# Warm-ups, transposes as multiplications, fillers and the copies of x1 in a recommendation tower on eight Trainium2 cores

## The chip, the cores and the metric

The kernel runs on all 8 cores of one Trainium2 chip. Each core works on its own 128 of the 1024 samples and exchanges nothing with the others. The metric is the device time in microseconds of the slowest core; lower is better. A profiled execution records every instruction of each engine: TensorE (PE, with its weight loads as PEld), VectorE (DVE), ScalarE (ACT), GpSimd (POOL) and SyncE (SP), and the clock that TensorE was granted, as a share of 2.4 GHz (1.00 is 2.4 GHz, 0.50 is 1.2 GHz).

## What is computed

The reference gathers one row of 16 numbers from each of 24 tables, so e has shape samples x 24 x 16. Three layers of pairwise products follow (the first two are in the first half of the kernel, where this change is), and then a small dense network:

```python
def _cin_forward(X0, Ws):
    F_ = X0.shape[1]
    Xk = X0
    outs = []
    for W in Ws:
        H_prev = Xk.shape[1]
        Wr = W.reshape(F_, H_prev, W.shape[1])
        Xk = jnp.einsum('bfd,bhd,fho->bod', X0, Xk, Wr)
        outs.append(Xk.sum(axis=2))
    return jnp.concatenate(outs, axis=1)
...
h = jnp.concatenate([z, dense_ctx], axis=1)
h = jnp.maximum(h @ W_top1 + b_top1, 0.0)
h = jnp.maximum(h @ W_top2 + b_top2, 0.0)
y = h @ W_top3
```

## The kernel before

The program of each engine is written out by hand as a list in a block of its own, with semaphores between them; nothing reorders it, so an instruction that waits holds up everything behind it on its engine. On a core there are four chunks of 32 samples; a chunk with its 16 values of d is 512 columns, one bank of PSUM. Two chunks are a half, c = 0 or 1, and u = 0 or 1 is the chunk within the half.

**Gather and split.** POOL issues 24 indirect DMAs, one per table (L266). As the tables of a group of four arrive, DVE splits their float32 values into three bfloat16 parts (`split`, L575 to L581), and ACT writes a permuted copy for layer three. The last split ends at 35.3 us. While this goes on, TensorE is idle until the ninth of the twelve gather semaphores; then it runs WARM_UP = 20 matmuls whose result nobody reads (`keep_warm`, L327, into x1_ps).

**Transposes and copies.** `transpose_parts` (L336) turns the parts so that features lie on partitions: 16 transposes of 128 columns, one per d, in bfloat16 into two banks of x2_ps. The matmul's weights are the parts (96 columns), and the identity streams through. ACT copies the first bank to x0_parts (two instructions, L671), DVE the second (`copy_parts`, L586).

**Layer one.** It has two halves with three groups g each. For each group TensorE spreads the left factors into x2_ps (`spread_lefts`, L347, two matmuls), ACT copies them to SBUF (L671), TensorE spreads the partners into spread_ps (`spread_partners`, L357), DVE multiplies the two (`square`, L595), and TensorE multiplies by w0 into x1_ps (`layer1`, L366). Left banks and partner banks alternate between two. After the third group of a half, x1 is copied twice into SBUF for both chunks: ACT takes u = 0 and DVE u = 1 (`copy_x1`, L601 on DVE), each in two instructions of 64 partitions.

**Layer two.** For a pair of feature tiles q, a half c and a chunk u, TensorE spreads x0 over the partitions (`spread_tiles`, L376, two matmuls), then DVE multiplies by x1 (`product`, L610), or, for q = 4 and 5, ACT copies the spread tile from x1_ps to SBUF (L671) and POOL multiplies there (L289). TensorE multiplies by w1 and sums in x2_ps (`layer2`, L411). A call `layer2(c, q, a)` needs both chunks of the product (c, q). The float32 matmuls of layers one and two appear in the trace as two records each. There are two slots of spread_ps, so the spread of the next product waits for the product before the last one. `PAIR_ORDER` says in which order the pairs of a half are summed. The pool spreads use x1_ps, so the first of them waits until both chunks of x1 of half 1 are copied.

**Layer three and the dense network** (L420 to L560) follow: a part for half 0 is woven into layer two, the part for half 1 and the dense network form the tail.

## Time and profile before

Three runs took 114.73, 115.07 and 115.25 us (median 115.07). The profiled execution took 115.23 us, of which the instructions of its slowest core span 113.4 us; 1.8 us lie around that span.

| core 0 of the profiled execution | busy us | share of the span |
|---|---|---|
| PE | 75.6 | 67% |
| PEld (beside PE) | 28.2 | 25% |
| DVE | 40.0 | 35% |
| ACT | 28.8 | 25% |
| POOL | 53.6 | 47% |

The spans of the eight cores go from 107.1 to 113.4 us, and their mean granted clock from 0.952 to 0.878. The chain of work that ended last has 55% of the span on PE, 18% issue, 10% on DVE and 10% on POOL; 24% of the span is `layer2` alone. In the table by slices, a digit is the busy share of one fortieth of the span in tenths; the line PEclk gives the granted clock in the same way. A busy PE in these views is a PE with a matmul in flight, which is not the same as one that streams columns all the time, and the last 0.17 us of a matmul record overlap the next one.

### The profile page before, as it was taken

How to read it: one execution, taken by the hardware profiler on the slowest of the kernel's cores; microseconds unless marked ns; L12 is line 12 of the kernel's file. 1: busy time of each engine (PE TensorE's matmuls, PEld its weight loads, DVE VectorE, ACT ScalarE, POOL GpSimd, SP SyncE). 2: the span in 40 equal slices, each digit the busy share in tenths (PEclk: the TensorE clock that was granted, in tenths of full speed). 3: DMA queues.
4: the chain of work that ended last, by engine and by line, in shares of the span. 5: the costliest groups of instructions: out<-in, count | busy, mean ns of one | idle time of the engine just before them, and what ended most of it. 6: DMA issues, size and time to landing. Idle time of an engine off the chain costs nothing.

```text
span 113.4 us, 1053 instructions; the slowest of 8 cores (107.1 to 113.4 us)
## 1 busy us (share of the span) xinstructions
PE 75.6 (67%) x384; PEld 28.2 (25%) x384; DVE 40.0 (35%) x74; ACT 28.8 (25%) x55; POOL 53.6 (47%) x47
## 2 busy tenths in 40 slices
PE   0000000004984799999954896999999999978892
PEld 0000000001334621212210111111222452836890
DVE  0053221120202226349849344440757535003021
ACT  4000111010101355248030333213544221025122
POOL 1777777776760064000000458689999992000000
PEclk9999999999999755599999555555999999999999
DMA  3899910000001500000000000000000000000000
GB/s 31 190 220 230 289 16 6 9 6 6 6 9 69 64 6 0 0 3 0 0 6 0 0 0 0 0 0 0 0 0 0 6 0 0 3 3 0 6 0 0
DMA packets 5704, 3.35 MB, mean 30 GB/s; under 512 B 3425, under 2 KB 5234, under 8 KB 5698
## 3 DMA queue, kind: packets, MB, share of 16 engines
q1 hardware_dynamic: 4928, 3.08, 11.6%
q0 software_dynamic: 768, 0.20, 2.1%
q8 instruction: 3, 0.05, 0.2%
q14 instruction: 3, 0.02, 0.1%
q10 hardware_dynamic: 2, 0.00, 0.0%
HBM read 3.08 MB, written 0.20 MB: 29 GB/s over the span
## 4 chain that ended last, share of the span: by engine, by line
PE 55%; issue 18%; DVE 10%; POOL 10%; DMA 3%; ACT 2%; DVEq 0%
PE x_ps L411 24%; POOL embedded L266 10%; PE spread_ps L376 5%; PE x_ps L366 5%; DVE products L610 3%; PE x_ps L347 3%; PE spread_ps L357 3%; PE x_ps L336 3%; PE x_ps L445 3%; DMA embedded<-in_tbl,ids_sb 2%; PE x_ps L376 2%; DVE x_twice L601 2%; DMA ids_sb<-in_ids 1%; DVE squares L595 1%; PE spread_ps L554 1%
## 5 line engine op out<-in xcount | busy, mean ns | idle before, releaser
L289 POOL TENSOR_TENSOR pool_products<-pool_spread,x_twice 128x1024 f32<-128x1024 f32 x8 | 18.7, 2350 | 23.4 <-ACT pool_spread L671 23.4
L266 POOL DMA_INDIRECT embedded<-in_tbl,ids_sb x24 | 23.4, 974 | 9.2 <-issue 7.0
L610 DVE TENSOR_TENSOR products<-spread_ps,x_twice 128x1024 f32<-128x1024 f32 x16 | 19.5, 1224 | 20.0 <-PE spread_ps L376 19.8
L327 PE MATMUL x_ps<-select_tile,ident_bf 128*128 128x512 bf16 x20 | 6.6, 507 | 27.0 <-DMA embedded<-in_tbl,ids_sb 27.0
L411 PE MATMUL x_ps<-products,w_sb 128*64 128x512 f32 x64 | 20.5, 727 | 2.8 <-DVE products L610 2.8
L671 ACT ACTIVATE pool_spread<-x_ps 128x1024 f32<-128x1024 f32 x8 | 8.2, 1023 | 19.3 <-PE x_ps L376 19.3
L327 PEld LDWEIGHTS x_ps<-select_tile,ident_bf 128*128 128x128 bf16 x20 | 2.4, 123 | 30.8 <-issue 29.8
L411 PE MATMUL x_ps<-pool_products,w_sb 128*64 128x512 f32 x32 | 9.9, 714 | 0.0
L595 DVE TENSOR_TENSOR squares<-squares,spread_ps 112x1024 f32<-112x1024 f32 (+2 forms) x6 | 7.2, 1219 | 6.8 <-PE spread_ps L357 4.4
L279 POOL TENSOR_TENSOR block_x<-grouped_x,mask 128x1536 f32<-128x1536 f32 x2 | 5.7, 2834 | 7.5 <-DMA grouped_x<-x_groups 7.5
L671 ACT ACTIVATE squares<-x_ps 112x512 f32<-112x512 f32 (+2 forms) x12 | 6.5, 592 | 7.5 <-PE x_ps L347 7.4
L575 DVE CAST embedded_parts<-embedded 128x64 bf16<-128x64 f32 x6 | 1.2, 195 | 20.2 <-DMA embedded<-in_tbl,ids_sb 17.2
L671 ACT ACTIVATE embedded_df<-embedded 128x64 f32<-128x64 f32 x6 | 2.2, 360 | 23.5 <-DMA embedded<-in_tbl,ids_sb 20.1
L366 PE MATMUL x_ps<-squares,w_sb 112*64 112x512 f32 (+2 forms) x24 | 7.7, 723 | 0.3 <-DVE squares L595 0.3
L376 PE MATMUL spread_ps<-x_parts,select_tile 32*128 32x512 bf16 x32 | 6.9, 438 | 0.0
L411 PEld LDWEIGHTS x_ps<-products,w_sb 128*64 128x64 f32 x64 | 4.5, 153 | 9.5 <-issue 5.8
L376 PE MATMUL x_ps<-x_parts,select_tile 32*128 32x512 bf16 x16 | 5.7, 523 | 1.5 <-DVE x_twice L601 1.5
L347 PE MATMUL x_ps<-x_parts,select_left 96*128 96x512 bf16 x12 | 5.5, 545 | 0.3 <-ACT squares L671 0.3
L376 PEld LDWEIGHTS spread_ps<-x_parts,select_tile 32*128 32x128 bf16 x32 | 1.5, 93 | 15.3 <-issue 11.3
L357 PE MATMUL spread_ps<-x_parts,select_partner 96*128 96x512 bf16 x12 | 4.9, 503 | 0.6 <-DVE x_parts L586 0.6
L336 PE MATMUL x_ps<-ident_bf,embedded_parts 128*96 128x128 bf16 x16 | 3.1, 347 | 1.8 <-DVE embedded_parts L581 1.8
L445 PE MATMUL x_ps<-inter,w_sb 128*64 128x64 f32 x48 | 3.1, 222 | 0.6 <-ACT inter L671 0.6
(74 smaller groups left out, 70.8 us busy)
## 6 DMA issues: line engine op xcount, KB each, us to landing
top_sb<-in_top SPq DMA_DIRECT2D x1, 512.0 KB
w_sb<-in_w SPq DMA_DIRECT2D x5, 96.0 KB
select_f_sb<-in_select_f SPq DMA_DIRECT2D x1, 448.0 KB
embedded<-in_tbl,ids_sb POOLq DMA_INDIRECT x24
w_sb<-in_w SPq DMA_DIRECT2D x1, 384.0 KB
top_z<-in_top SPq DMA_DIRECT2D x1, 256.0 KB
select_g_sb<-in_select_g SPq DMA_DIRECT2D x1, 192.0 KB
x_groups<-embedded_df SPq DMA_DIRECT2D x1, 192.0 KB
```

The source lines that it names most:

```text
L266: nc.gpsimd.indirect_dma_start(out=embedded[:, f, :], out_offset=None, in_=tables[f], in_offset=bass.IndirectOffsetOnAxis(ap=ids_sb[:, f:f ...
L289: nc.gpsimd.tensor_tensor(pool_products[:, n % POOL_RING], pool_spread[:, n], x1_twice[:, c, u].unsqueeze(1).broadcast_to([P, 2, BANK]), A ...
L327: nc.tensor.matmul(x1_ps[:, 0], ident_bf16[:], select_tile[:].rearrange("p f h -> p (f h)")[:, 0:BANK], start=True, stop=True)
L336: mm = nc.tensor.transpose(parts_banks[0:X0_ROWS, bank, n * P:(n + 1) * P], embedded_parts[:, :, :, d].rearrange("p j r -> p (j r)"), iden ...
L347: nc.tensor.matmul(left_banks[n % 2], select_left[0:X0_ROWS, g, :], x0_parts[0:X0_ROWS, k * BANK:(k + 1) * BANK], start=True, stop=True).t ...
L357: mm = nc.tensor.matmul(spread_ps[:, n % 2, u, :], select_partner[0:X0_ROWS, g, :], x0_parts[0:X0_ROWS, k * BANK:(k + 1) * BANK], start=Tr ...
L366: mm = nc.tensor.matmul(x1_ps[u * HIDDEN:(u + 1) * HIDDEN, c, :], w0_sb[0:rows, g, :], squares[0:rows, g, (2 * c + u) * BANK:(2 * c + u + ...
L376: mm = nc.tensor.matmul(to[:, a, :], select_tile[rows, 2 * t:2 * t + 2, :].rearrange("p f h -> p (f h)"), x0_parts[rows, k * BANK:(k + 1) ...
L411: mm = nc.tensor.matmul(x2_ps[u * HIDDEN:(u + 1) * HIDDEN, c, :], w1_sb[:, t % 2, t // 2, :], of_q[:, a, :], start=(q == order[0] and a == ...
L595: nc.vector.tensor_tensor(at, at, spread_ps[rows, n % 2].rearrange("p u n -> p (u n)"), ALU.mult).then_inc(squares_made, 1)
L610: nc.vector.tensor_tensor(products[:, n % RING], slot_of(c, q, u), x1_twice[:, c, u].unsqueeze(1).broadcast_to([P, 2, BANK]), ALU.mult).th ...
L671: return nc.scalar.activation(dst, src, ACT.Copy)
```

## The change

Eight more warm-ups are run (28). The transposes become ordinary matmuls with the same weights, whose streamed operand is the identity two or three times side by side: the first and second of the four d of a bank write 384 columns, the third 256 and the fourth 128, and what is written beyond a matmul's own 128 columns is overwritten by the next ones. The result is float32 and fills four banks (those of spread_ps) in place of two. ACT copies banks 0 and 2, one instruction each, DVE bank 1 in one and bank 3 in two halves. Seven filler matmuls are put into TensorE's list: three behind the transposes, two before the left spreads of the second group and two before those of the third. The left spreads of the first group now stand ahead of its partners and wait for half of bank 3 only. ACT makes all eight copies of x1, after the last left copy of layer one; DVE makes none. In layer two, pair 3 of half 0 is summed ahead of pair 4, and two pool spreads and two DVE spreads stand elsewhere.

```diff
-WARM_UP = 20
+WARM_UP = 28
+COPIES = 3
-PAIR_ORDER = ((0, 1, 2, 4, 3, 5), (0, 4, 1, 2, 5, 3))
+PAIR_ORDER = ((0, 1, 2, 3, 4, 5), (0, 4, 1, 2, 5, 3))
...
-        parts_banks = x2_ps[:].bitcast(BF16)
+        parts_banks = spread_ps[:].rearrange("p a u n -> p (a u) n")
...
                 for d in range(DIM):
-                    bank, n = divmod(d, HALF_D)
-                    mm = nc.tensor.transpose(parts_banks[0:X0_ROWS, bank, n * P:(n + 1) * P],
-                                             embedded_parts[:, :, :, d].rearrange("p j r -> p (j r)"), ident_bf16[:])
-                    if n == HALF_D - 1:
+                    bank, n = divmod(d, PARTS_D)
+                    copies = min(COPIES, PARTS_D - n)
+                    mm = nc.tensor.matmul(parts_banks[0:X0_ROWS, bank, n * P:(n + copies) * P],
+                                          embedded_parts[:, :, :, d].rearrange("p j r -> p (j r)"),
+                                          ident_bf16[:, 0:copies].rearrange("p n m -> p (n m)"), start=True, stop=True)
+                    if n == PARTS_D - 1:
                         mm.then_inc(parts_transposed, 1)
...
             transpose_parts()
-            for copied in parts_copied[0:2]:
-                pe.wait_ge(copied, 1)
-            spread_partners(0, 0)
+            keep_warm(3)
+            pe.wait_ge(parts_copied[0], 2)
+            pe.wait_ge(parts_copied[1], 1)
             pe.wait_ge(parts_copied[2], 1)
             spread_lefts(0, 0)
+            spread_partners(0, 0)
+            keep_warm(2)
             spread_lefts(0, 1)
+            pe.wait_ge(parts_copied[3], 1)
             spread_partners(0, 1)
+            keep_warm(2)
...
-            layer2(0, 4, 0)
             spread_for_pool(4)
-            layer2(0, 4, 1)
+            layer2(0, 3, 0)
             spread_for_dve(1, 0, 0)
             spread_for_pool(5)
-            layer2(0, 3, 0)
+            layer2(0, 3, 1)
             spread_for_dve(1, 0, 1)
             spread_for_pool(6)
-            layer2(0, 3, 1)
+            layer2(0, 4, 0)
             spread_for_dve(1, 1, 0)
+            spread_for_pool(7)
+            layer2(0, 4, 1)
+            spread_for_dve(1, 1, 1)
...
-            for g in range(L1_GROUPS):
-                square(0, g)
-            square(1, 0)
-            copy_x1(0, 1)
-            square(1, 1)
-            square(1, 2)
-            product(0, 0, 0)
-            product(0, 0, 1)
-            product(0, 1, 0)
-            copy_x1(1, 1)
-            product(0, 1, 1)
-            for n in DVE_UNITS[4:]:
+            copy_parts(1, slice(0, CHUNKS)).then_inc(parts_copied[1], 1)
+            copy_parts(3, slice(0, 2)).then_inc(parts_copied[2], 1)
+            copy_parts(3, slice(2, 4)).then_inc(parts_copied[3], 1)
+            for c in range(PAIRS):
+                for g in range(L1_GROUPS):
+                    square(c, g)
+            for n in DVE_UNITS:
                 product(*n)
```

How the instructions stand shows at three places. In these rows the output is named ahead of the arrow and the inputs behind it, then the size of the output; x2 or x4 counts equal instructions in a row.

TensorE from the transposes to the first matmul of layer one, before:

```order
L336 MATMUL x2_ps<-ident_bf16,embedded_parts 96x128 x16
L357 MATMUL spread_ps<-x0_parts,select_partner 128x512 x2
L347 MATMUL x2_ps<-x0_parts,select_left 128x512 x4
L357 MATMUL spread_ps<-x0_parts,select_partner 128x512 x2
L347 MATMUL x2_ps<-x0_parts,select_left 128x512 x2
L366 MATMUL x1_ps<-squares,w0_sb 64x512 x2
```

The same place after, from the last four of the 16 matmuls with the repeated identity on:

```order
L339 MATMUL spread_ps<-ident_bf16,embedded_parts 96x384 x2
L339 MATMUL spread_ps<-ident_bf16,embedded_parts 96x256
L339 MATMUL spread_ps<-ident_bf16,embedded_parts 96x128
L329 MATMUL x1_ps<-select_tile,ident_bf16 128x512 x3
L351 MATMUL x2_ps<-x0_parts,select_left 128x512 x2
L361 MATMUL spread_ps<-x0_parts,select_partner 128x512 x2
L329 MATMUL x1_ps<-select_tile,ident_bf16 128x512 x2
L351 MATMUL x2_ps<-x0_parts,select_left 128x512 x2
L361 MATMUL spread_ps<-x0_parts,select_partner 128x512 x2
L329 MATMUL x1_ps<-select_tile,ident_bf16 128x512 x2
L351 MATMUL x2_ps<-x0_parts,select_left 128x512 x2
L370 MATMUL x1_ps<-squares,w0_sb 64x512 x2
```

The fillers (L329, into x1_ps) stand ahead of each left spread, the first left spread (x2_ps from select_left) has moved ahead of the first partner spread, and the lefts of the first two groups are no longer one run of four.

TensorE in layer two, from the second call for pair 2 of half 0, before (a spread into spread_ps is for DVE, one into x1_ps for POOL):

```order
L411 MATMUL x2_ps<-products,w1_sb 64x512 x2
L376 MATMUL spread_ps<-x0_parts,select_tile 128x512 x2
L411 MATMUL x2_ps<-pool_products,w1_sb 64x512 x2
L376 MATMUL x1_ps<-x0_parts,select_tile 128x512 x2
L411 MATMUL x2_ps<-pool_products,w1_sb 64x512 x2
L376 MATMUL spread_ps<-x0_parts,select_tile 128x512 x2
L376 MATMUL x1_ps<-x0_parts,select_tile 128x512 x2
L411 MATMUL x2_ps<-products,w1_sb 64x512 x2
```

The same place after:

```order
L415 MATMUL x2_ps<-products,w1_sb 64x512 x2
L380 MATMUL spread_ps<-x0_parts,select_tile 128x512 x2
L380 MATMUL x1_ps<-x0_parts,select_tile 128x512 x2
L415 MATMUL x2_ps<-products,w1_sb 64x512 x2
L380 MATMUL spread_ps<-x0_parts,select_tile 128x512 x2
L380 MATMUL x1_ps<-x0_parts,select_tile 128x512 x2
L415 MATMUL x2_ps<-products,w1_sb 64x512 x2
L380 MATMUL spread_ps<-x0_parts,select_tile 128x512 x2
L380 MATMUL x1_ps<-x0_parts,select_tile 128x512 x2
L415 MATMUL x2_ps<-pool_products,w1_sb 64x512 x2
```

The two calls on pool_products of pair 4 stood directly behind the spread of pair 3; now the two calls for pair 3 come first and those for pair 4 behind three more spreads.

DVE from the copies of the parts to the products, before:

```order
L586 COPY x0_parts<-x2_ps 96x2x256 x2
L595 TENSOR_TENSOR squares<-squares,spread_ps 112x1024
L595 TENSOR_TENSOR squares<-squares,spread_ps 128x1024
L595 TENSOR_TENSOR squares<-squares,spread_ps 96x1024
L595 TENSOR_TENSOR squares<-squares,spread_ps 112x1024
L601 COPY x1_twice<-x1_ps 64x512 x2
L595 TENSOR_TENSOR squares<-squares,spread_ps 128x1024
L595 TENSOR_TENSOR squares<-squares,spread_ps 96x1024
L610 TENSOR_TENSOR products<-spread_ps,x1_twice 128x1024 x3
L601 COPY x1_twice<-x1_ps 64x512 x2
L610 TENSOR_TENSOR products<-spread_ps,x1_twice 128x1024 x13
```

The same place after:

```order
L594 CAST x0_parts<-spread_ps 96x4x128
L594 CAST x0_parts<-spread_ps 96x2x128 x2
L603 TENSOR_TENSOR squares<-squares,spread_ps 112x1024
L603 TENSOR_TENSOR squares<-squares,spread_ps 128x1024
L603 TENSOR_TENSOR squares<-squares,spread_ps 96x1024
L603 TENSOR_TENSOR squares<-squares,spread_ps 112x1024
L603 TENSOR_TENSOR squares<-squares,spread_ps 128x1024
L603 TENSOR_TENSOR squares<-squares,spread_ps 96x1024
L612 TENSOR_TENSOR products<-spread_ps,x1_twice 128x1024 x16
```

The four copies of x1 (x1_twice) between the squares and between the products are gone from DVE; on ACT eight of them now stand in one run behind the last left copy.

## Rows read from the trace of the kernel before

**Rows 1.** Spans and mean granted TensorE clock by core.

```profile
core 0: 113.4 us, clock 0.879
...
core 7: 107.1 us, clock 0.952
```

**Rows 2.** Busy by stretch, core 0: from:to, length, engines (instructions), PEclk, DMA share, GB/s.

```profile
core 0: us, PE busy (x) PEld busy (x) DVE busy (x) ACT busy (x) POOL busy (x), PEclk, DMA share, GB/s
36.00:38.00 2.00, 2.00 (x13) 2.00 (x13) 0.00 (x0) 0.85 (x2) 0.00 (x0) 1.00 0.15 40
38.00:40.00 2.00, 1.39 (x6) 0.70 (x6) 0.75 (x2) 0.23 (x1) 0.00 (x0) 0.56 0.79 85
...
60.00:62.00 2.00, 0.63 (x4) 0.09 (x2) 1.94 (x3) 0.00 (x0) 0.00 (x0) 1.00 0.00 0
...
64.00:78.00 14.00, 13.10 (x38) 1.99 (x36) 4.90 (x4) 3.17 (x4) 10.75 (x6) 0.50 0.00 0
```

**Rows 3.** The same view of core 7.

```profile
60.00:62.00 2.00, 0.39 (x2) 0.12 (x2) 1.94 (x3) 0.50 (x1) 0.00 (x0) 1.00 0.00 0
```

**Rows 4.** Timeline of core 0: start, length, engine, line, operation, idle before and releaser.

```profile
27.43 0.15 PEld L327 LDWEIGHTS x_ps<-select_tile,ident_bf 128*128 128x128 bf16 x1 [0.27 <-issue]
...
35.50 3.11 PE L336 MATMUL x_ps<-ident_bf,embedded_parts 128*96 128x128 bf16 x16 [1.83 <-DVE embedded_parts L581]
...
38.64 0.75 DVE L586 COPY x_parts<-x_ps 96x512 bf16<-96x512 bf16 x2 [3.29 <-PE x_ps L336]
...
40.01 1.06 PE L347 MATMUL x_ps<-x_parts,select_left 96*128 96x512 bf16 x2
```

**Rows 5.** Timeline of core 3: the transposes.

```profile
35.59 3.06 PE L336 MATMUL x_ps<-ident_bf,embedded_parts 128*96 128x128 bf16 x16 [0.83 <-issue]
```

**Rows 6.** All instructions of line 336, core 0: durations in ns, first and last start.

```profile
L336 PE MATMUL x_ps<-ident_bf,embedded_parts x16: 342/343/393, 35.5 to 38.2; 128*96 128x128 bf16 x16
```

**Rows 7.** Timeline of core 0: one round of layer one at clock 1.00.

```profile
49.13 0.60 PE L357 MATMUL spread_ps<-x_parts,select_partner 96*128 96x512 bf16 x2
...
49.57 0.59 PE L347 MATMUL x_ps<-x_parts,select_left 96*128 96x512 bf16 x2
49.84 1.22 DVE L595 TENSOR_TENSOR squares<-squares,spread_ps 112x1024 f32<-112x1024 f32 x1 [1.51 <-PE spread_ps L357]
49.99 1.08 ACT L671 ACTIVATE squares<-x_ps 128x512 f32<-128x512 f32 x2 [1.43 <-PE x_ps L347]
...
51.11 0.60 PE L357 MATMUL spread_ps<-x_parts,select_partner 96*128 96x512 bf16 x2
```

**Rows 8.** Timeline of core 0: the copies of x1 and the first products.

```profile
55.40 2.36 DVE L610 TENSOR_TENSOR products<-spread_ps,x_twice 128x1024 f32<-128x1024 f32 x2 [0.37 <-PE spread_ps L376]
...
56.62 1.20 ACT L671 ACTIVATE x_twice<-x_ps 64x512 f32<-64x512 f32 x2 [3.10 <-PE x_ps L366]
57.90 1.08 PE L411 MATMUL x_ps<-products,w_sb 128*64 128x512 f32 x4 [1.32 <-DVE products L610]
...
62.16 0.61 PE L376 MATMUL x_ps<-x_parts,select_tile 32*128 32x512 bf16 x2 [1.53 <-DVE x_twice L601]
...
101.40 1.03 ACT L671 ACTIVATE x<-x_ps 128x256 f32<-128x256 f32 x2 [3.22 <-PE x_ps L411]
```

**Rows 9.** Timeline of core 7: PE in layer two, and ACT behind its end.

```profile
56.81 1.08 PE L411 MATMUL x_ps<-products,w_sb 128*64 128x512 f32 x4 [1.32 <-DVE products L610]
...
61.07 0.39 PE L376 MATMUL x_ps<-x_parts,select_tile 32*128 32x512 bf16 x2 [1.53 <-DVE x_twice L601]
...
62.23 1.08 PE L411 MATMUL x_ps<-products,w_sb 128*64 128x512 f32 x4 [0.77 <-DVE products L610]
...
66.50 1.08 PE L411 MATMUL x_ps<-products,w_sb 128*64 128x512 f32 x4 [1.10 <-DVE products L610]
...
82.40 1.08 PE L411 MATMUL x_ps<-pool_products,w_sb 128*64 128x512 f32 x4 [1.30 <-POOL pool_products L289]
...
95.00 1.03 ACT L671 ACTIVATE x<-x_ps 128x256 f32<-128x256 f32 x2 [3.22 <-PE x_ps L411]
```

More of the change, by code:

```diff
@@ L51 @@
 X0_ROWS = PAIR_ROWS * QUAD_PAIRS
-HALF_D = DIM // 2
+PARTS_D = BANK // P
 GROUP_OF = (0, 0, 1, 0, 1, 2)
@@ L130, in dlrm_cin_tower @@
         ident = sb("ident", [P, P])
-        ident_bf16 = sb("ident_bf16", [P, P], BF16)
+        ident_bf16 = sb("ident_bf16", [P, COPIES, P], BF16)
         select_f_sb = sb("select_f_sb", [P, QUADS + 1, P])
@@ L174, in dlrm_cin_tower @@
         parts_transposed = sem("parts_transposed")
-        parts_copied = [sem(f"parts_copied_{n}") for n in range(3)]
+        parts_copied = [sem(f"parts_copied_{n}") for n in range(4)]
         left_made, left_copied = sem("left_made"), sem("left_copied")
@@ L229, in z3_places, with parts_places @@
             return z23[HIDDEN:P, columns], z3_banks[c][HIDDEN:P, 0:PAIR_B]
-        def parts_places(bank, c):
-            to = x0_parts[0:X0_ROWS, 2 * c * BANK:2 * (c + 1) * BANK].rearrange("p (k d b) -> p k d b", k=2, d=DIM)
-            of = parts_banks[0:X0_ROWS, bank].rearrange("p (d k b) -> p k d b", d=HALF_D, b=CHUNK_B)
-            return to[:, :, bank * HALF_D:(bank + 1) * HALF_D], of[:, 2 * c:2 * c + 2]
+        def parts_places(bank, k):
+            d = slice(bank * PARTS_D, (bank + 1) * PARTS_D)
+            to = x0_parts[0:X0_ROWS, :].rearrange("p (k d b) -> p k d b", k=CHUNKS, d=DIM)
+            of = parts_banks[0:X0_ROWS, bank].rearrange("p (d k b) -> p k d b", d=PARTS_D, b=CHUNK_B)
+            return to[:, k, d], of[:, k]
         block = ctx.enter_context(nc.Block())
@@ L326, in keep_warm @@
                 for _ in range(n):
-                    nc.tensor.matmul(x1_ps[:, 0], ident_bf16[:], select_tile[:].rearrange("p f h -> p (f h)")[:, 0:BANK],
+                    nc.tensor.matmul(x1_ps[:, 0], ident_bf16[:, 0], select_tile[:].rearrange("p f h -> p (f h)")[:, 0:BANK],
                                      start=True, stop=True)
@@ L581, in split, with copy_parts @@
                 nc.vector.tensor_tensor(parts[2], rest, parts[1], ALU.subtract).then_inc(parts_made, 1)
-            def copy_parts(c):
-                dve.wait_ge(parts_transposed, 2)
-                to, of = parts_places(1, c)
-                nc.vector.tensor_copy(to, of).then_inc(parts_copied[1 + c], 1)
+            def copy_parts(bank, k):
+                dve.wait_ge(parts_transposed, bank + 1)
+                to, of = parts_places(bank, k)
+                return nc.vector.tensor_copy(to, of)
             def square(c, g):
@@ L596, in square @@
                                         ).then_inc(squares_made, 1)
-            def copy_x1(c, u):
-                dve.wait_ge(x1_made, c + 1)
-                for rows in (slice(0, HIDDEN), slice(HIDDEN, P)):
-                    nc.vector.tensor_copy(x1_twice[rows, c, u], x1_ps[u * HIDDEN:(u + 1) * HIDDEN, c]
-                                          ).then_inc(x1_twice_ready[c][u], 1)
             def product(c, q, u):
@@ L615, in _ @@
             dve.wait_ge(select_loaded, 48)
-            nc.vector.tensor_copy(ident_bf16[:], ident[:])
+            nc.vector.tensor_copy(ident_bf16[:], ident[:].unsqueeze(1).broadcast_to([P, COPIES, P]))
             for g, first, end, i in LEFT_PIECES:
@@ L630, in _ @@
                 split(i)
-            copy_parts(0)
-            copy_parts(1)
-            for g in range(L1_GROUPS):
-                square(0, g)
-            square(1, 0)
-            copy_x1(0, 1)
-            square(1, 1)
-            square(1, 2)
-            product(0, 0, 0)
-            product(0, 0, 1)
-            product(0, 1, 0)
-            copy_x1(1, 1)
-            product(0, 1, 1)
-            for n in DVE_UNITS[4:]:
+            copy_parts(1, slice(0, CHUNKS)).then_inc(parts_copied[1], 1)
[5 more added lines that the diff above has]
+            for n in DVE_UNITS:
                 product(*n)
@@ L725, in _ @@
                 permute_x0(i)
-            act.wait_ge(parts_transposed, 1)
-            for c in range(PAIRS):
-                to, of = parts_places(0, c)
-                mm = copy(to, of)
-            mm.then_inc(parts_copied[0], 1)
+            for bank in (0, 2):
+                act.wait_ge(parts_transposed, bank + 1)
+                to, of = parts_places(bank, slice(0, CHUNKS))
+                copy(to, of).then_inc(parts_copied[0], 1)
             for g in range(L1_GROUPS):
@@ L737, in _ @@
             copy_left(1, 1, 1)
-            copy_x1(0, 0)
             copy_left(1, 2, 0)
             copy_left(1, 2, 1)
-            copy_x1(1, 0)
+            for c in range(PAIRS):
+                for u in range(2):
+                    copy_x1(c, u)
             for n in range(len(POOL_UNITS)):
```

2 lines of the change are left out of this document (removed).

## The prediction

> **What bounds the kernel now.** I read the spans and clocks of the cores first. Core 7 spans 107.1 us at a mean granted clock of 0.952, core 0 spans 113.4 at 0.879 [rows 1]: one program, and over 6 us between them. So the clock is read next, by stretches. On core 0 it is 1.00 from 36 to 38 us, falls in 38 to 40, and is at 0.50 throughout 64 to 78, where TensorE has a matmul in flight for 13.10 of 14 us [rows 2]. Where TensorE is that full and slow, it is the bound. From 80 us to the last matmul of layer two it is full again at 1.00, so the chain is mostly TensorE, with 24% of the span in L411.
>
> The first fall comes while TensorE looks busy for 2.00 of 2 us [rows 2]. What it runs there are 16 transposes of 128 columns, started 0.18 us apart: the first at 35.5 and the last at 38.2 [rows 6]. At 2.4 GHz 128 columns take 0.053 us, so the array streams 30% of that time. Ahead of them it had nothing for 1.83 us [rows 4]. The second fall, at 62 us, comes after TensorE was busy for 0.63 of 2 us in 60 to 62 [rows 2]: the first spread for POOL waits there for DVE's copy of x1, 1.53 us [rows 8]. Core 7 has 0.39 us of work in the same two microseconds [rows 3] and keeps its clock to the end. So the second fall isn't certain; it depends on how the holes lie on a core, and core 7 shows layer two without it. A warning on the view: it prints 1.00 for the warm-ups too, though their weight loads are 0.15 us long with 0.27 idle between them [rows 4], and 512 columns in 0.42 us are 1.2 GHz.
>
> **The change, part by part.** All dates are of core 0; the profiled execution took 115.23 us, 1.83 more than its span, and 0.16 more than the median of the runs.
>
> Warm-ups. Eight more take 8 x 0.216 = 1.7 us at the full clock (two matmuls of 512 columns pass in 49.57 - 49.13 = 0.44 [rows 7]). The idle stretch ahead of the transposes is 1.83 us [rows 4], and 0.17 more because a record ends later than the array is free. So core 0 loses nothing. Core 3 has only 0.83 + 0.17 = 1.0 [rows 5] and starts its transposes 0.7 late. Bounds for the slowest core: 0 and 0.9. I take 0.6, since core 3 is as slow as core 0.
>
> Transposes. Now the 16 matmuls stream 36 x 128 = 4608 columns in place of 2048. A matmul with three copies takes 384 / 2400 = 0.160 us, less than the 0.18 at which they start today. That pitch is therefore set by the strided load of the 96 weights, and I leave it: 16 x 0.18 = 2.9, the array free at 38.4, no loss. The other end, loads and columns one behind the other, adds (288 - 128) / 2400 = 0.067 each, 1.1 us in all; the warm-ups' weight loads lie inside the matmul before them [rows 4], which speaks against it. The Trainium skill ("TensorE: Matmul & The Clock Gate", The mechanism) says that weight loads overlap with matmuls in flight only when they go to different row groups. By it the sum would be 1.1 us longer; the warm-ups of this trace contradict it, as theirs use all rows and still hide.
>
> Copies of the parts, and order. DVE's last copies start at 38.64 and the first left spread stands at 40.01 [rows 4]. Now it waits for half of bank 3 only. That copy is of float32, which no row shows in this size: 0.37 (the bfloat16 half of today, 0.75 / 2) to 0.7; with half as many columns I take 0.4. Then 38.64 + 0.40 + 0.14 = 39.2, where three fillers (0.65 from 38.4) have just ended. Gain 0.8.
>
> Layer one at the full clock. From the first left matmul to ACT's copy is 0.42, the copies are 1.08, a square is 1.22 [rows 7]. The first square runs 40.7 to 41.9. The two fillers push the next lefts to 40.5, ACT's copy ends at 42.0, the second square ends at 43.2. From the third on a round is TensorE's: partners 0.43, lefts 0.43 and layer1 some 1.0, or 1.9 (1.98 from 49.13 to 51.11 with a short wait in it [rows 7]). The squares start at 43.9, 45.8, 47.7 and 49.6; the last ends at 50.8. Today it ends 0.37 ahead of the first product at 55.40 [rows 8], at 55.0. Gain 4.2 (the 0.8 is in it): some 3.4 come from the clock and DVE's freed 1.4 us. The fillers are covered by ACT's copies; at half clock seven take 3.0 us and lie in the path.
>
> Copies of x1. Eight by ACT at 0.60 [rows 8]. Those of half 0 start after the last left copy, near 48.9, and end at 51.3, so DVE's first two products run from 50.9 to 53.3 without a wait. Layer two starts at 53.4 in place of 57.90 [rows 8]: 4.5 earlier. Those of half 1 start at 52.3, when layer1 is done, and end at 54.7; TensorE comes to the first pool spread only at 56.1. POOL starts near 57.5, some 6 us earlier.
>
> Layer two. From its first matmul to the copy behind its last, core 0 takes 101.40 - 57.90 = 43.5 us [rows 8] and core 7, at 1.00 throughout, 95.00 - 56.81 = 38.2 [rows 9]. In the latter TensorE waits 1.53, 0.77, 1.10 and 1.30 us [rows 9], 4.7 in all. The first two and the last (POOL's products late) go. What comes: for pairs 1, 2 and 3 of half 0 it must see both products of a pair before it goes on, 1.1 us each time as at 66.50 [rows 9], since pair 4 no longer fills in. So 38.2 - 4.7 + 3.3 = 36.8.
>
> Tail: 113.4 - 101.4 = 12.0 us, at clock 1.00 already, not touched.
>
> Sum: 53.4 + 36.8 + 12.0 = 102.2 of span, 102.8 with the late start, + 1.8 = **104.6 us**, 10.6 below the profiled execution.
>
> **The rivals.** (A) The forecast, 103 to 106.5. (B) The clock stays up through the start, but falls on the slowest core in layer two. For: the metric takes the worst of eight cores, the holes of 1.1 us now come three times in a row, and core 0 fell after such holes. Against: core 7 held with larger ones. Price: core 0's second fall cost 43.5 - 38.2 = 5.3, so 104.6 + 5.3 = 109.9; a short one costs 1 or 2. (C) The repeated identity doesn't hold the clock, and it falls near 38 us as today. For: nothing in the trace shows such a matmul. Against: the array streams 2.25 times as many columns in the same time and no idle stretch is left ahead of it. Price: the 3.4 of layer one, and 1 for fillers in the path: 109. What I weigh here is also a rule of the Trainium skill ("TensorE: Matmul & The Clock Gate", Part 4: PE-mode transpose): a transpose doesn't count as busy for the clock the way a matmul does. By it C falls away and A stands. This trace agrees so far that the clock fell behind 2.9 us of them. (D) Slower than before. Place: layer two. The mechanism is the moved pair 4: today the two calls for pair 4 directly behind each other are what fills TensorE on core 0 before its clock returns at 79 us. Without them it might stay at 1.2 GHz to the end. The second fall cost 5.3 us for 17 us at half clock, 0.31 us each; from 36 us at half clock on everything else is used up (104.6 + 0.31 x 36 = 115.8), which needs both stretches and nearly all of layer two. (E) The starts are later still (1.1 for serial loads, 0.9 for warm-ups) with A's clock: 106.5.
>
> **How the numbers follow.** A with E 0.64, B 0.22, C 0.05, D 0.06 (0.01 of it ending within 0.5% of before), and 0.03 for a gain of over 12.5 us. The forecast is A's 104.6. The range has to take in most of B, so 102.6 to 110.2. About 0.5% is what a measurement of this kernel can tell from no change. Faster by more 0.94, within 0.01, slower 0.05.
>
> **What the profile afterwards would show.** Right: on most cores PEclk without a 5 from 31 us to the tail and spans within 1 us of each other; L339 at 0.18 us pitch; the last square ending near 51; L415 from 53.4 to near 90; the first pool product near 57. Wrong: clocks near 0.9 on some cores with spans of 108 (B); half clock at 40 us (C); a wait of TensorE for ACT's x1 copies, which would mean that one engine can't carry all eight; POOL as releaser of L415 late in layer two.

## The result and the profile after

The changed kernel takes 106.06 us (median of four executions: 104.66, 106.02, 106.11, 106.27) against 115.16 for the kernel before on the same chip (114.73 to 115.82): ratio 0.915, 95% interval 0.897 to 0.933. Some executions of a program on all eight cores fall into a slower state; the ratios and their intervals leave those out and the medians don't, so a ratio here is not exactly that of the two medians. The forecast was 104.6 with a range of 102.6 to 110.2. The profiled execution took 106.11 us.

Spans and clocks by core, where [rows 1] had 107.1 to 113.4 us and 0.879 to 0.952:

```profile
core 0: 104.3 us, clock 0.984
core 1: 102.8 us, clock 1.000
...
core 7: 102.9 us, clock 1.000
```

Cores 0 and 5 have 0.984 and 104.3 us, the other six 1.000 and 102.3 to 102.9. In the execution of 104.66 us all eight have 1.000 and spans of 102.0 to 102.8. The page of core 0, one of the two slowest, gives, in its parts 1, 2 and 4, busy time, granted clock by fortieths of the span, and the shares of the chain that ended last:

```profile
PE 67.7 (65%) x398; PEld 28.5 (27%) x399; DVE 38.6 (37%) x71; ACT 31.2 (30%) x59; POOL 53.6 (51%) x47
...
PEclk9999999999999999999985999999999999999999
...
POOL 37%; PE 32%; issue 20%; DMA 4%; ACT 4%; DVE 1%; POOLq 0%; DVEq 0%
```

PEclk has one short dip near 55 us where before there were two long ones. PE has 32% of the chain, where it had 55% before. Of POOL's 37% the gather is 22, which the change doesn't touch, and its products for layer two are 11, where all of POOL had 10 before. The chain of core 5, equally slow, has POOL at 15%, of which the products are 11 again. So POOL's products now stand in the path of layer two. Core 0 by stretches, as in [rows 2]:

```profile
36.00:38.00 2.00, 2.00 (x14) 2.00 (x12) 0.69 (x1) 0.68 (x2) 0.00 (x0) 1.00 0.16 46
38.00:40.00 2.00, 2.00 (x11) 1.05 (x11) 0.75 (x2) 0.89 (x2) 0.00 (x0) 1.00 0.77 86
52.00:54.00 2.00, 0.90 (x6) 0.23 (x4) 1.65 (x2) 1.20 (x3) 0.00 (x0) 0.99 0.00 0
54.00:57.50 3.50, 3.50 (x10) 0.40 (x6) 1.23 (x1) 1.17 (x2) 0.00 (x0) 0.52 0.00 0
...
64.00:78.00 14.00, 12.89 (x64) 2.94 (x60) 8.24 (x7) 6.16 (x7) 13.77 (x10) 1.00 0.00 0
```

The stretch from 38 to 40 has 1.00 in place of 0.56, that from 64 to 78 has 1.00 in place of 0.50. New is 54 to 57.5 at 0.52, behind two microseconds with 0.90 of work. The start of core 0 and its way into layer two in the timeline, as in [rows 4] and [rows 8]:

```profile
26.99 7.71 PE L329 MATMUL x_ps<-select_tile,ident_bf 128*128 128x512 bf16 x28 [26.99 <-DMA embedded<-in_tbl,ids_sb]
...
35.53 3.06 PE L339 MATMUL spread_ps<-ident_bf,embedded_parts 128*96 128x384 bf16 x16 [0.83 <-DVE embedded_parts L589]
...
38.63 0.75 DVE L594 CAST x_parts<-spread_ps 96x256 bf16<-96x256 f32 x2 [0.75 <-PE spread_ps L339]
...
39.20 0.59 PE L351 MATMUL x_ps<-x_parts,select_left 96*128 96x512 bf16 x2
...
50.03 1.22 DVE L603 TENSOR_TENSOR squares<-squares,spread_ps 96x1024 f32<-96x1024 f32 x1 [0.76 <-PE spread_ps L361]
...
53.80 1.85 PE L415 MATMUL x_ps<-products,w_sb 128*64 128x512 f32 x4 [1.10 <-DVE products L612]
```

The first left spread stands at 39.20, as forecast; the last square ends at 51.25 (forecast 50.8) and layer two starts at 53.80 (53.4), in place of 55.0 and 57.90. Core 7 keeps its clock, so its layer two is the one to hold against [rows 9]:

```profile
53.98 1.08 PE L415 MATMUL x_ps<-products,w_sb 128*64 128x512 f32 x4 [1.09 <-DVE products L612]
...
58.03 1.08 PE L415 MATMUL x_ps<-products,w_sb 128*64 128x512 f32 x4 [1.10 <-DVE products L612]
58.07 2.36 POOL L291 TENSOR_TENSOR pool_products<-pool_spread,x_twice 128x1024 f32<-128x1024 f32 x1 [16.17 <-ACT pool_spread L666]
...
78.20 1.94 PE L415 MATMUL x_ps<-pool_products,w_sb 128*64 128x512 f32 x8 [0.64 <-POOL pool_products L291]
...
90.80 1.03 ACT L666 ACTIVATE x<-x_ps 128x256 f32<-128x256 f32 x2 [3.22 <-PE x_ps L415]
```

90.80 - 53.98 = 36.8 us, the forecast's value. But the wait for POOL, which was to go, is there, 0.64 in place of 1.30. From that matmul to the ACT copy it is 12.60 us in both kernels (95.00 - 82.40 and 90.80 - 78.20), so what layer two gains lies ahead of it, in the date on which POOL's products are ready. Core 0 reaches the same ACT copy at 92.23, 38.4 us behind its first matmul of layer two, so its short dip costs 1.6.

### The profile page after: what moved, and what is told of

Read it like the earlier page. It is cut to its first block, busy times and chain, and to the rows that moved or that the text cites. A ratio compares the mean times of both kernels' runs of the same rounds, so it can differ in the third digit from the quotient of the medians.

```text
span 104.3 us, 1083 instructions; the slowest of 8 cores (102.3 to 104.3 us)
## 1 busy us (share of the span) xinstructions
PE 67.7 (65%) x398; PEld 28.5 (27%) x399; DVE 38.6 (37%) x71; ACT 31.2 (30%) x59; POOL 53.6 (51%) x47
## 4 chain that ended last, share of the span: by engine, by line
POOL 37%; PE 32%; issue 20%; DMA 4%; ACT 4%; DVE 1%; POOLq 0%; DVEq 0%
POOL embedded L268 22%; POOL pool_products L291 11%; PE x_ps L415 9%; PE spread_ps L339 3%; PE x_ps L370 3%; PE x_ps L449 3%; PE x_ps L351 2%; PE spread_ps L361 2%; POOL z_tree L307 2%; DMA embedded<-in_tbl,ids_sb 2%; POOL block_x L281 2%; DMA ids_sb<-in_ids 2%; PE x_ps L329 1%; ACT squares L666 1%; ACT x_twice L666 1%
## 5 line engine op out<-in xcount | busy, mean ns | idle before, releaser
L329 PE MATMUL x_ps<-select_tile,ident_bf 128*128 128x512 bf16 x34 | 9.5, 432 | 27.0 <-DMA embedded<-in_tbl,ids_sb 27.0
L415 PE MATMUL x_ps<-products,w_sb 128*64 128x512 f32 x64 | 18.2, 653 | 4.4 <-DVE products L612 4.4
L329 PEld LDWEIGHTS x_ps<-select_tile,ident_bf 128*128 128x128 bf16 x35 | 3.7, 110 | 31.8 <-issue 28.9
L415 PE MATMUL x_ps<-pool_products,w_sb 128*64 128x512 f32 x32 | 8.1, 606 | 0.7 <-POOL pool_products L291 0.7
L415 PEld LDWEIGHTS x_ps<-products,w_sb 128*64 128x64 f32 x64 | 4.3, 140 | 10.4 <-issue 5.0
L370 PE MATMUL x_ps<-squares,w_sb 112*64 112x512 f32 (+2 forms) x24 | 6.5, 618 | 0.0
L666 ACT ACTIVATE x_twice<-x_ps 64x512 f32<-64x512 f32 x8 | 4.7, 591 | 1.3 <-PE x_ps L370 1.1
L380 PE MATMUL x_ps<-x_parts,select_tile 32*128 32x512 bf16 x16 | 4.1, 379 | 0.0
L666 ACT ACTIVATE z<-x_ps 64x32 f32<-64x32 f32 (+2 forms) x5 | 1.0, 200 | 10.2 <-PE x_ps L449 5.6
L666 ACT ACTIVATE x<-x_ps 128x256 f32<-128x256 f32 x4 | 2.1, 613 | 5.5 <-PE x_ps L415 5.5
L351 PE MATMUL x_ps<-x_parts,select_left 96*128 96x512 bf16 x12 | 3.6, 380 | 0.0
```

Source lines behind the costliest of these rows:

```text
L329: nc.tensor.matmul(x1_ps[:, 0], ident_bf16[:, 0], select_tile[:].rearrange("p f h -> p (f h)")[:, 0:BANK], start=True, stop=True)
L351: nc.tensor.matmul(left_banks[n % 2], select_left[0:X0_ROWS, g, :], x0_parts[0:X0_ROWS, k * BANK:(k + 1) * BANK], start=True, stop=True).t ...
L370: mm = nc.tensor.matmul(x1_ps[u * HIDDEN:(u + 1) * HIDDEN, c, :], w0_sb[0:rows, g, :], squares[0:rows, g, (2 * c + u) * BANK:(2 * c + u + ...
L380: mm = nc.tensor.matmul(to[:, a, :], select_tile[rows, 2 * t:2 * t + 2, :].rearrange("p f h -> p (f h)"), x0_parts[rows, k * BANK:(k + 1) ...
L415: mm = nc.tensor.matmul(x2_ps[u * HIDDEN:(u + 1) * HIDDEN, c, :], w1_sb[:, t % 2, t // 2, :], of_q[:, a, :], start=(q == order[0] and a == ...
L666: return nc.scalar.activation(dst, src, ACT.Copy)
```

## The experiments

All are on eight cores. The kernel before, run with each set on the same chip, had medians of 115.09, 115.22, 115.18 and 115.30 us.

### One part of the change alone

**Only the first part: warm-ups, transposes, copies of the parts, fillers, order of the first lefts.** The copies of x1, `PAIR_ORDER` and the list of layer two are those of before. Against the changed kernel:

```diff
...
+            layer2(0, 4, 0)
             spread_for_pool(4)
-            layer2(0, 3, 0)
+            layer2(0, 4, 1)
...
-            for c in range(PAIRS):
-                for g in range(L1_GROUPS):
-                    square(c, g)
-            for n in DVE_UNITS:
+            for g in range(L1_GROUPS):
+                square(0, g)
+            square(1, 0)
+            copy_x1(0, 1)
...
```

> Only the first part of the change: 28 warm-ups, repeated identity, four banks, fillers, the order up to the lefts. Copies of x1 (half of them on DVE) and the order of layer two are those of before. Theory: layer one at the full clock, DVE's copy of x1 between the squares costs 1.4, so the last square ends near 52.5 instead of 55.0, gain 2.5 to 3.4 us; the second fall of the clock in layer two stays on the slowest core: median 111 to 113. Rival (the two falls hang together: without the first there is no second): 2.5 + 5.3 less, median 106 to 108.

Measured: 111.70 us (111.35 to 111.80). PEclk of the slowest core:

```profile
PEclk9999999999999999999996555557999999999999
```

The first fall is gone on all eight cores. The second is there on seven, short (some 3.5 us at a time) on two of them and 13.6 to 17 us long on five; core 7, without it, has a span of 103.9. The theory holds, as does its range; the rival that ties the falls together doesn't.

**Only the second part: all copies of x1 on ACT and the new order of layer two**, warm-ups and start as before.

> Only the second part of the change: all copies of x1 on ACT and the new order of layer two; warm-ups, transposes and start as before. Theory: the clock falls near 38 us as before and layer one stays slow, but without DVE's copy the last square ends 1.4 earlier (53.6), and layer two on a core at full clock takes 36.8 instead of 38.2: gain 1.4 + 1.4 = 2.8, median 112 to 113 if the second fall stays on the slowest core. Rival (the second fall comes from TensorE's wait for DVE's copy of x1, which is gone): no 0.5 in PEclk behind 55 us on any core, median 107 to 108.5. Second rival (one engine with eight copies is late): POOL's first product not earlier than 58 and no gain.

Measured: 109.47 us (109.04 to 109.58).

```profile
PEclk9999999999999855556999999999999999999999
```

Every core falls near 38 us and none behind 51 us; spans 104.6 to 107.2. That is the rival's mechanism, though the time lies 1 us above its 107 to 108.5: the second fall goes with the copies or the order. The two parts bring 3.4 and 5.6 us against the 115.09 of their chip, 9.0 together; the whole change brought 9.1.

**Only the copies of x1 on ACT**, in the kernel before:

```diff
...
-            for g in range(L1_GROUPS):
-                square(0, g)
-            square(1, 0)
-            copy_x1(0, 1)
-            square(1, 1)
-            square(1, 2)
...
-            copy_x1(0, 0)
             copy_left(1, 2, 0)
             copy_left(1, 2, 1)
-            copy_x1(1, 0)
+            for c in range(PAIRS):
+                for u in range(2):
+                    copy_x1(c, u)
```

> The kernel before with one edit: all eight copies of x1 on ACT, behind its last left copy; start, order of layer two and everything else as before. Theory (the copies alone take the second fall away, the new order of layer two adds nothing to them): like the second part of the change in one, 109 to 110 us, no long stretch at 0.50 behind 55 us on any core. Rival (the order has a share once layer one ends late): 110.5 to 113, with long stretches at 0.50 on some cores.

Measured: 109.25 us (108.67 to 109.79), ratio 0.949, 0.942 to 0.956.

```profile
PEclk9999999999999755557999999999999999999999
```

No core falls behind 50 us. So the move of the four copies from DVE to ACT (with ACT's own ones put behind the last left copy) gives 5.9 of the 9.1 us by itself, and the new order adds nothing to it: 109.25 without and 109.47 with it.

### One part of the change undone

**The identity once.** `COPIES = 1` in place of 3.

> The changed kernel with the identity only once behind each transposing matmul (128 columns), all else kept: 28 warm-ups, seven fillers, order, copies of x1. Theory (columns streamed, not the presence of a matmul, hold the clock): PEclk falls near 38 us on most cores as before, layer one runs at 1.2 GHz, the last square ends near 54 to 55 instead of 51.3, median 109 to 111 us. Rival 1 (the mode: an ordinary matmul counts for the clock whatever its width, a transpose does not): no fall at 38, median 105 to 107 like the changed kernel. Rival 2 (the eight more warm-ups or the fillers hold it): no fall here, nor in the next kernel. The pitch of the 16 matmuls stays 0.18 us by the theory that their weight load sets it.

Measured: 107.57 us (106.23 to 107.65).

```profile
PEclk9999999999999975599999999999999999999999
```

Cores 1, 3 and 4 fall near 38 us, for 3.5 to 7 us; five cores don't, and core 5 has a span of 101.7. The theory's 109 to 111 is missed. The repeated identity is worth some 1.5 us, not the 4.4 of rival C: it isn't what mainly holds the clock. The 16 multiplications take as long with 128 columns as with up to 384: 3.06 us for the group of them on core 0 in both kernels, and the weight loads fill 2.95 us of it in both. So the weight load sets the pitch here, and the wider streams are free.

**The transpose operation of before** in the same four banks (bfloat16 result):

```diff
-        parts_banks = spread_ps[:].rearrange("p a u n -> p (a u) n")
+        parts_banks = spread_ps[:].bitcast(BF16).rearrange("p a u n -> p (a u) n")[:, :, 0:BANK]
...
-                    copies = min(COPIES, PARTS_D - n)
-                    mm = nc.tensor.matmul(parts_banks[0:X0_ROWS, bank, n * P:(n + copies) * P],
-                                          embedded_parts[:, :, :, d].rearrange("p j r -> p (j r)"),
-                                          ident_bf16[:, 0:copies].rearrange("p n m -> p (n m)"), start=True, stop=True)
+                    mm = nc.tensor.transpose(parts_banks[0:X0_ROWS, bank, n * P:(n + 1) * P],
+                                             embedded_parts[:, :, :, d].rearrange("p j r -> p (j r)"), ident_bf16[:, 0])
```

> The changed kernel with the transposes of the kernel before (TensorE's transpose operation, bfloat16 result, 128 columns) in the same four banks, all else kept. Theory (columns): the same fall near 38 us as with the single identity, within 1 us of it, 109 to 111. Rival 1 (mode): a fall here and none with the single identity, so over 3 us between the two. Rival 2 (warm-ups or fillers): no fall here either, 105 to 107.

Measured: 107.45 us (107.16 to 107.77), the same as with the single identity; here two cores of eight fall near 38 us. The clock doesn't tell a transpose from a multiplication of 128 columns in these runs. The Trainium skill ("TensorE: Matmul & The Clock Gate", Part 4: PE-mode transpose) says that a transpose doesn't count as busy in the same way; 107.45 against 107.57, and two falling cores against three, show no such difference here.

**20 warm-ups** in place of 28.

> The changed kernel with 20 warm-ups in place of 28, all else kept. The single identity brought the fall near 38 us back on only three of eight cores, so something besides the columns holds the clock. Theory W (it is the gap of 1 to 2 us ahead of the transposes that the eight more warm-ups close): the clock falls between 36 and 40 us on at least five cores, layer one is slower by 2 to 3.4 us, median 108 to 110. Rival F (the fillers behind the transposes hold it): no fall, median 105.5 to 106.5, a little faster on cores on which the warm-ups run over.

Measured: 105.67 us (105.48 to 106.01), ratio 0.913, 0.909 to 0.917: no loss. Three cores have a short fall at 37 us, and they are the three with the longest stretch without work ahead of the transposes: 2.31, 2.36 and 2.69 us on cores 7, 4 and 2, against 1.27 to 2.04 on the others. So theory W sees something real, but it costs them no more than core 3 loses by a short fall near 54 us: their spans are 103.5 to 103.9, its own 104.2. On core 0 the transposes start at 35.29 behind 1.55 us without work, and the clock stays.

**No fillers**: the three calls of `keep_warm` behind the transposes taken out.

> The changed kernel without its seven fillers, all else kept. Theory W (warm-ups and identity hold the clock up to 38 us; behind it the waits for the copies are short): no fall on most cores, median 105.5 to 107. Rival F (the fillers hold it): TensorE then has under 0.5 us of work between 38.2 and 40.5, the clock falls near 40 us on at least five cores, median 108 to 110. If the fillers cost anything in the path (the second group's lefts behind two of them), the second square starts up to 0.4 us earlier here.

Measured: 106.61 us (104.61 to 107.48), ratio 0.910, 0.896 to 0.924. Two cores of the profiled execution fall near 41 us, and one execution is as fast as any of the changed kernel. Against the changed kernel's 104.66 to 106.27 neither a loss nor a gain can be told in the whole. The trace tells more: on core 0 it is 44.46 - 39.21 = 5.25 us from DVE's copies of bank 3 to the third square, and 44.10 - 38.63 = 5.47 in the changed kernel, with the same 0.22 on cores 2 and 6. So the fillers do lie in the path, by 0.2 us; what they give in return is the clock on cores 1 and 3, if it is they that hold it.

**The order of layer two of before**, with all copies of x1 on ACT.

> The changed kernel with layer two in the order of before (pair 4 ahead of pair 3 in half 0), copies of x1 still all on ACT. Theory P (POOL's chain, without a hole from 60.8 us on, sets when its products for pair 4 of half 1 come, 78.2 us): the wait of 1.1 us ahead of pair 3 goes and comes back as a longer wait for POOL there, median within 0.5 us of the changed kernel, no second fall. Rival 1 (TensorE's waits add up, as the forecast had it): 1.1 us faster. Rival 2 (the new order is what keeps the second fall away): 0.50 in PEclk for 13 us behind 60 us on most cores, median 109 to 111.

Measured: 105.65 us (104.71 to 106.29), ratio 0.907, 0.900 to 0.913. Core 7, TensorE and POOL:

```profile
58.16 2.36 POOL L291 TENSOR_TENSOR pool_products<-pool_spread,x_twice 128x1024 f32<-128x1024 f32 x1 [13.98 <-ACT pool_spread L666]
...
78.29 1.94 PE L415 MATMUL x_ps<-pool_products,w_sb 128*64 128x512 f32 x8 [1.30 <-POOL pool_products L291]
```

The wait of 1.1 ahead of pair 3 is gone, and the wait for POOL has grown from 0.64 to 1.30. From POOL's first product to TensorE's taking of pair 4 of half 1 it is 78.29 - 58.16 = 20.13 us here and 78.20 - 58.07 = 20.13 in the changed kernel. That is theory P. The time, 0.4 below the changed kernel's, shows no gain: the two sets of executions overlap almost wholly.

**The copies of x1 split between ACT and DVE as before**, new order of layer two kept.

> The changed kernel with the copies of x1 split between ACT and DVE as before, new order of layer two kept. Theory (the second fall comes from TensorE's waits of 1.32 and 1.53 us for DVE around 53 and 58 us, which these copies cause): the fall near 60 us is back on at least five cores, price 3 to 5 us, median 109 to 111.5. Rival (the new order had removed it): no long fall, only the 1.4 us of DVE's copy and 1.5 for the wait ahead of the pool spread, less what POOL's chain hides: 107 to 108.5.

Measured: 115.48 us (114.84 to 116.07), as slow as the kernel before and 4 us above the top of what the theory gave.

```profile
PEclk9999999999999999999995555555589999999999
```

The fall lasts until 83 us on core 2 (and on core 1), against 75.5 at most with the old order in the first experiment, and 115.48 - 111.70 = 3.8 us stand between the two orders, which are all that differs between these two kernels. TensorE on core 2, ahead of pair 3:

```profile
73.25 1.97 PE L415 MATMUL x_ps<-products,w_sb 128*64 128x512 f32 x4 [0.90 <-DVE products L618]
```

The cores that fall for long have this further wait while their clock is down; with the old order, where pair 4 stands there, none of them has it. That fits rival D's mechanism: without the two calls for pair 4 directly behind each other, the clock comes back later. That this wait and nothing else in the order delays it wasn't tried. Core 5, at full clock throughout, has a span of 103.8, so the copies by themselves cost about 1 us; the other 8 are clock.

### What bounds layer two, and a faster version

**Spreads for DVE one call earlier**, in half 0:

```diff
+            spread_for_dve(0, 1, 0)
             layer2(0, 0, 0)
-            spread_for_dve(0, 1, 0)
+            spread_for_dve(0, 1, 1)
             layer2(0, 0, 1)
-            spread_for_dve(0, 1, 1)
+            spread_for_dve(0, 2, 0)
             spread_for_pool(0)
             layer2(0, 1, 0)
```

and so on up to pair 4.

> The changed kernel with TensorE's order in half 0 of layer two altered: each spread for DVE stands one layer2 call earlier, so that DVE has its next product's tile while TensorE multiplies. That takes away the waits of 1.1 us ahead of pairs 1, 2 and 3. Theory P (POOL's chain is the bound up to 78 us): almost all of the 3.3 us comes back as a wait for POOL's products of pair 4 of half 1, 3 to 4 us in place of 0.64; median within 0.7 us of the changed kernel, 105.3 to 106.5, layer two 36.2 to 36.8 on a core at full clock. Rival (TensorE's waits add up): 3 us faster, 102.5 to 103.5.

Measured: 106.90 us (106.80 to 107.00), ratio 0.927, 0.923 to 0.932: slower than with the waits. Core 7, TensorE in the timeline, then two stretches:

```profile
53.55 1.08 PE L415 MATMUL x_ps<-products,w_sb 128*64 128x512 f32 x4 [0.65 <-DVE products L612]
...
77.39 3.68 PE L415 MATMUL x_ps<-pool_products,w_sb 128*64 128x512 f32 x8 [4.26 <-POOL pool_products L291]
```

```profile
73.00:76.00 3.00, 0.14 (x2) 0.00 (x0) 1.22 (x1) 0.51 (x2) 3.00 (x2) 1.00 0.00 0
76.00:83.00 7.00, 5.61 (x26) 2.62 (x28) 0.00 (x0) 0.49 (x2) 7.00 (x4) 0.52 0.01 2
```

All three waits of 1.1 are gone and come back as one of 4.26, as theory P has it. What it hadn't: a hole of that size brings the clock down on all eight cores, for 3.5 to 7 us, and so the time lies above its 105.3 to 106.5. Near 54 us, where the wait is now 0.65, no core falls.

**The same, and POOL's own work moved:**

```diff
             block_diagonal(0)
-            product(0, 4, 0)
-            product(0, 4, 1)
-            product(0, 5, 0)
-            product(0, 5, 1)
+            block_diagonal(1)
+            for c in range(PAIRS):
+                for q in POOL_PAIRS:
+                    product(c, q, 0)
+                    product(c, q, 1)
             reduce_z1(0)
-            block_diagonal(1)
-            product(1, 4, 0)
-            product(1, 4, 1)
-            product(1, 5, 0)
-            product(1, 5, 1)
             reduce_z1(1)
```

> The same early spreads, and on POOL the block diagonal of half 1 (2.84 us) moved ahead of its first product, into the idle time from 42 us on, and the two reductions for z1 (2.8 us each) behind its last product. Theory P: POOL's products for pair 4 of half 1 are then 5.6 us earlier, nothing waits for them, and both the 3.3 and the 0.64 go: layer two 32.5 to 33.5 in place of 36.8 on a core at full clock, median 101.5 to 102.8. Rival 1 (DVE or ACT become late instead, since TensorE has each tile only one call ahead): waits of 0.3 to 0.7 at each pair, 103 to 104.5. Rival 2 (the clock falls more often with TensorE's work packed otherwise): 104 to 106.

Measured: **100.12 us** (100.00 to 100.30), ratio 0.868, 0.866 to 0.871, faster than both kernels and 1.4 below the theory's 101.5. All eight cores have clock 1.000, spans 97.6 to 98.4. Core 7 (`layer2` is line 411 here):

```profile
53.48 1.08 PE L411 MATMUL x_ps<-products,w_sb 128*64 128x512 f32 x4 [0.65 <-DVE products L608]
...
85.77 1.03 ACT L662 ACTIVATE x<-x_ps 128x256 f32<-128x256 f32 x2 [3.22 <-PE x_ps L411]
```

Layer two takes 85.77 - 53.48 = 32.3 us in place of 36.8: 4.5 us. Another 1.4 of the 5.9 is that no core has the short fall any more, as the next experiment prices it. POOL's move without the early spreads wasn't run, so the 4.5 can't be divided between the two. Part 4 of its page says what bounds it now (11 of PE's 61% are the warm-ups, which are in this chain):

```profile
PE 61%; POOL 21%; issue 7%; DMA 5%; DVE 2%; ACT 2%; POOLq 0%; DVEq 0%
```

**Four fillers between the layers**, in the changed kernel and nothing else:

```diff
-            def keep_warm(n):
+            def keep_warm(n, bank=x1_ps[:, 0]):
...
             pe.wait_ge(w1_loaded, 16 * 2 * NJ)
+            keep_warm(4, x2_ps[:, 1])
             layer2(0, 0, 0)
```

> The changed kernel with four more fillers, ahead of the first matmul of layer two, into the bank of x2_ps that half 1 uses later; nothing else. They take 4 x 0.216 = 0.86 us of the 1.09 that TensorE waits there for DVE's second product. Theory (that wait, between the two layers, is what lets the clock of one or two cores fall for 3.4 us near 54 us, and that alone is what puts most executions of the changed kernel 1.5 above the fastest): no 0.50 between 50 and 60 us on any core, all spans at 102 to 103, every execution at 104.3 to 105.0. Rival (the short falls come from the holes within layer two as well): a median of 105.5 to 106.3 as before, with 0.984 on one or two cores. Bound on the price: if the fillers stand in the path, the first matmul of layer two starts later than 53.98 on cores at full clock.

Measured: 104.71 us (104.58 to 104.88, five executions), ratio 0.907, 0.901 to 0.913. No core of any execution has a clock under 0.999. Core 7:

```profile
52.57 1.04 PE L329 MATMUL x_ps<-select_tile,ident_bf 128*128 128x512 bf16 x4
53.64 1.08 PE L415 MATMUL x_ps<-products,w_sb 128*64 128x512 f32 x4
```

They lie in the wait and cost nothing. None of five executions has a fall, where three of the four of the changed kernel have one, and the six of the version before, whose wait at that place is 0.65, have none either. So the hole of 1.1 us there is what lets one or two cores fall in most executions, and the fall is the whole distance between 104.7 and 106.06; the three holes of 1.1 us further on don't bring the clock down by themselves.

## Why the prediction was right, and where not

**What bounds the kernel.** Right on both falls as the main cost, and that the second comes from TensorE's waits around DVE's copies of x1: moving the copies alone gives 5.9.

**Warm-ups.** Taken at 0.6 late for the slowest core. Cores 0 and 5 aren't late. Core 1 is, by 0.65: its last split ends at 34.94, its transposes start at 35.74 with no idle ahead, where core 0 has 0.15 between the two. It isn't the slowest core. Eight warm-ups fewer lose nothing.

**Transposes.** No longer than before, as forecast: 3.06 us on core 0. The Trainium skill ("TensorE: Matmul & The Clock Gate", The mechanism) has weight loads overlap only for other row groups in one sentence; by that they would have taken 1.1 more, and this trace disagrees. The same section of the Trainium skill also has loads into a background weight buffer pulled ahead, and with that the 3.06 us agree; the forecast had not taken it up.

**Copies and order.** 0.41 to 0.42 for one float32 half (the two together take 0.75), 0.4 forecast, and the first left at 39.20. Right.

**Layer one.** Squares forecast to start at 43.9, 45.8, 47.7 and 49.6 stand at 44.10, 46.08, 48.05 and 50.03. The third square is 0.2 late, and from there on a round is 1.98 and not 1.9. The row of 1.98 was there [rows 7] and was rounded away as holding a short wait. Together they put the first product 0.4 later. Gain 3.8 and not 4.2.

**Fillers.** Forecast to push the second lefts to 40.5, where they stand, and to be covered by ACT's copies. They aren't quite: without them the third square comes 0.2 us earlier. What their loss does to the whole kernel's time can't be told.

**Copies of x1.** Half 0 at 49.17 to 51.6, half 1 at 52.75 to 55.2, no wait for them: one engine carries all eight. POOL starts at 58.07 on core 7, 57.5 forecast.

**Layer two.** The sum came out at 36.8 and measured 36.8, but one term of it failed: "the first two and the last (POOL's products late) go". The last stays. Waits are 3 x 1.10 + 0.64 = 3.9 where the forecast had 3.3, and 0.6 of other time went that no idle row shows. That the two make up for each other is luck. More than that, the forecast's way of adding TensorE's waits is wrong here: POOL's chain sets the date of 78.2, and waits of TensorE ahead of it are free. Two experiments took one and three such waits away and won nothing. POOL as releaser of L415 late in layer two is a sign that the prediction itself had named as one of being wrong.

**Clock, and the chances.** Case A with a short fall of 1.4 us on one or two cores is what most executions show; B had named a short one at "1 or 2" and didn't put it into the value. With it the forecast would have been 106.0, and without the fall the kernel measures 104.71 (four fillers) against the 104.6 given. That these two meet is in part luck: the 0.6 for a late start on the slowest core didn't come, and the 0.4 of layer one, which wasn't forecast, made up for most of it. Rival E's 106.5 is summed wrongly: 104.6 holds 0.6 of the warm-ups' 0.9 already, so it should have been 106.0. Rival C was argued from the columns alone; with one copy only three cores of eight fell. What replaced the argument: the new start as a whole takes the first fall away (on eight of eight cores), and no single one of warm-ups, fillers and identity is needed for most of it: their loss costs 0, not measurable, and 1.5 us. No run left out two of them, nor undid the earlier first lefts with the four banks, so which of these holds the clock stays open. Rival D wasn't met, but the order that it named costs 3.8 us as soon as DVE's copies are back, which fits its mechanism.

## What to carry to other kernels

Look in the clock first for what an engine's small waits cost: four copies that keep TensorE waiting 1.3 to 1.5 us cost about 1 us themselves and 5 to 8 through the clock. Before waits of the busiest engine are added up as gains, follow the chain of the slow engine without holes (POOL here): nothing ahead of the date that it sets is won, and a hole that is pushed together in front of that date costs clock. Move that engine's work which nobody needs yet into its idle time as well: the reordering that lost 0.8 us by itself is part of a gain of 5.9 with it, 4.5 of it in layer two and 1.4 by the clock.

## What the runs showed of the hardware that wasn't expected

On two of eight cores the other engines begin to copy the transposed banks late. On core 0 ACT's copy of the first bank starts 0.95 us behind the first transposing multiplication. Core 5 of the same execution:

```profile
34.97 3.06 PE L339 MATMUL spread_ps<-ident_bf,embedded_parts 128*96 128x384 bf16 x16 [0.44 <-DVE embedded_parts L589]
...
37.98 1.08 ACT L666 ACTIVATE x_parts<-spread_ps 96x512 bf16<-96x512 f32 x2 [3.75 <-PE spread_ps L339]
38.03 1.35 DVE L594 CAST x_parts<-spread_ps 96x512 bf16<-96x512 f32 x3 [3.21 <-PE spread_ps L339]
```

Both engines start 3.0 us behind it, within 0.05 us of each other, though the first bank had been written for 2 us; the first left then comes 4.23 behind the first multiplication in place of 3.67. In all 14 profiled executions of this study, the kernel before's included, exactly two cores show it, 1 and 3 or 5 and 7, with 2.6 to 3.8 us from the first transpose to ACT's copy, and the delay ends between 37.7 and 38.8 us. On core 5 here the reload of x0 is under way then (DMA share 0.86 from 37 to 38 us); what holds the copies back wasn't tried, nor whether it happens outside profiled executions. It may bear on the clock: in the executions with one identity, with transposes and without fillers, both late cores (1 and 3) are among those that fall near 38 or 41 us, and only one other core is, while with the whole new start no late core falls there. With 20 warm-ups the late cores keep their clock and three others fall, so this can't be the only hole that counts. It is a coincidence seen, not a cause shown.
